# Attention scores as two-part fp32r products on the two halves of TensorE's array, masks split to the same halves, row maxima in pairs, four store buffers in the projections

## The chip, the cores and the metric

The kernel runs on one core of one Trainium2 chip. The metric is the device time of a run in microseconds (us); three runs of the kernel before took 1272.15, 1272.21 and 1281.34 us, and the median, 1272.21 us, is its time. A core has five engines with queues of their own: TensorE (PE; its weight loads are shown apart as PEld), VectorE (DVE), ScalarE (ACT), GpSimd (POOL) and SyncE (SP), which here issues most of the DMA transfers. They meet only at semaphores.

## The reference

The program is a small language model tower over 2 x 1024 tokens with hidden size 256: a token embedding, then two layers. What the change touches is the attention of both layers, 16 heads of 16 channels, causal:

```python
# layer 0
scores = jnp.einsum('bhqd,bhkd->bhqk', q, k) * hs ** (-0.5)
p = jax.nn.softplus(scores)
p = p * p
p = p * causal
attn = p / (jnp.sum(p, axis=-1, keepdims=True) + 1e-09)
# layer 1
score = jnp.einsum('bhnd,bhmd->bhnm', q, k) * scale
score = jnp.where(causal, score, -jnp.inf)
attn = jax.nn.softmax(score, axis=-1)
```

Around it stand layer norms, the projections to q, k and v and the one behind the attention, a mixture of eight experts in layer 0 and an MLP of 1024 hidden units in layer 1. All is in fp32.

## The kernel before, in words

The stages follow one another, each in a block of its own with a barrier between: embedding; for each layer the projections (`qkv_phase`), attention, output projection (`proj_phase`); experts behind layer 0, MLP behind layer 1.

**Projections.** For each of two batches there are eight units `u` (q or k, two halves of the features, two halves of 512 tokens). TensorE makes a unit as two fp32 matmuls of 512 columns (L415; the trace holds two records for each fp32 matmul) in one of two PSUM banks. ScalarE writes the high part in bf16 (L388), VectorE the rest, the middle and the low part (L368, L372, L374), and SyncE stores the three parts to the DRAM tensor `qk_parts` (L449). The parts lie in `splits`, which has two buffers: ScalarE waits until the store of the unit before the last has landed. TensorE waits for the first of VectorE's operations of the unit before the last. When the eight stores of batch 0 have landed, SyncE loads the first stack (L479), and then serves batch 1. Between the batches' units TensorE makes the v columns (L426).

**Stacks.** Four heads form a group, eight groups in all (`NG`). A stack holds q and k of four heads as six times 16 rows each (`Q_PARTS`, `K_PARTS`), so that one bf16 matmul over 96 rows adds up the six products of parts that matter. Three stacks are in turn in use.

**Attention.** Keys go in strips of 128 (`STRIPS`) against up to 512 queries, and each group has 20 steps (`UNITS`): two heads a step for strips of 384 or 512 columns, four heads for shorter ones. `pe_scores` makes the scores of a step (L512) and adds the causal mask on diagonal strips with one more matmul of 128 columns (L516). In layer 0 VectorE caps them (L674), ScalarE takes exp and ln (L661, L663), VectorE the maximum with the score (L684), GpSimd the square (L699). In layer 1 ScalarE takes exp (L1318) from one of two pairs of banks, so TensorE may be two steps ahead. Some steps later TensorE multiplies with the values (`pe_values`, L536), four heads at once, each on 32 columns of the array.

**Maxima.** Softmax needs each row's maximum first. `MAXES` lists 48 blocks of scores a group, again made by TensorE (L1269, masks L1272) in one of three banks, and VectorE reduces each (L1335). The maxima of the next group are made during the first 14 steps of a group. Then TensorE transposes them (L1278), VectorE splits them in three bf16 parts (L1348 to L1355), and SyncE writes these as three more rows into the stack (L1243), against rows of ones in k, before that group's first scores. The maxima of the first group stand alone at the start of the stage.

## Time and profile before

| what | value |
|---|---|
| median of three runs | 1272.21 us |
| the profiled execution | 1279.71 us, its span 1278.0 us |
| mean granted clock of TensorE | 0.844 |
| TensorE busy | 1012.2 us, 79% |
| VectorE busy | 850.3 us, 67% |
| ScalarE busy | 646.8 us, 51% |
| GpSimd busy | 430.7 us, 34% |
| stages, from | embedding 0, projections 62, softplus 134.9, output projection and experts 511, projections 757, softmax 825.6, output projection and MLP 1147 |

"Busy" is the share of the span in which at least one instruction of the engine is shown; a busy TensorE need not be at its peak. The granted clock is given as a share of 2.4 GHz: 1.00 is that level, 0.50 is 1.2 GHz, and a number between is a mix over the stretch. Idle time is shown with the instruction that ended it.

### The profile page before, as it was taken

To read this page: it belongs to the slowest core of one execution; us is meant where nothing else is said; L and a number is where in the kernel's file an instruction comes from. 1 tells how busy PE (TensorE), PEld (TensorE's weight loads), DVE (VectorE), ACT (ScalarE), POOL (GpSimd) and SP (SyncE) were. 2 spreads that over 40 slices of the span, in tenths; PEclk is the share of its full clock that TensorE was granted. 3 is DMA by queue.
4 is the path that set the end of the run, shared out by engine and by line. 5 is a ranking of instruction groups with operands and counts; after the bars stand their busy time and mean duration, and the time that the engine had idled before them with its cause. 6 is when DMAs were issued, how large, how long until landed. Compare 5 with 4: busy or idle time off the path is not lost. (4 is left out here: it accounts for less than half of the span.)

```text
span 1278.0 us, 17706 instructions
## 1 busy us (share of the span) xinstructions
PE 1012.2 (79%) x5617; PEld 516.7 (40%) x5617; DVE 850.3 (67%) x1561; ACT 646.8 (51%) x866; POOL 430.7 (34%) x337
## 2 busy tenths in 40 slices
PE   4877677677777776767999818789888988888999
PEld 4734322222221221653555414333343333337788
DVE  5384799998999998564555475587676666707422
ACT  2523788887888887212222213215544555563642
...
DMA packets 46748, 73.13 MB, mean 57 GB/s; under 512 B 8208, under 2 KB 28944, under 8 KB 46416
## 3 DMA queue, kind: packets, MB, share of 16 engines
...
q14 instruction: 31, 0.25, 0.1%
...
## 5 line engine op out<-in xcount | busy, mean ns | idle before, releaser
L512 PE MATMUL ps<-stacks 96*128 96x512 bf16 (+7 forms) x768 | 241.5, 389 | 105.6 <-DVE soft_probs L684 95.2
L699 POOL TENSOR_TENSOR soft_probs<-soft_probs 128x1024 f32<-128x1024 f32 (+2 forms) x160 | 274.5, 1722 | 94.1 <-DVE soft_probs L684 94.0
L1335 DVE TENSOR_REDUCE mx<-ps 128x1 f32<-128x512 f32 (+3 forms) x384 | 186.2, 549 | 68.7 <-PE ps L1272 54.4
L1318 ACT ACTIVATE probs<-ps 128x1024 f32<-128x1024 f32 (+2 forms) x160 | 147.4, 937 | 152.8 <-PE ps L516 89.3
L512 PEld LDWEIGHTS ps<-stacks 96*128 96x128 bf16 (+1 forms) x768 | 74.8, 108 | 285.3 <-DVE soft_probs L684 189.3
L684 DVE TENSOR_TENSOR soft_probs<-ps,soft 128x1024 f32<-128x1024 f32 (+2 forms) x160 | 177.8, 1112 | 18.3 <-ACT soft L663 16.9
L674 DVE TENSOR_SCALAR soft<-ps 128x1024 f32<-128x1024 f32 (+2 forms) x160 | 177.1, 1108 | 11.9 <-PE ps L516 6.9
L661 ACT ACTIVATE soft<-soft 128x1024 f32<-128x1024 f32 (+2 forms) x160 | 154.7, 967 | 53.6 <-DVE soft L674 50.8
L663 ACT ACTIVATE soft<-soft 128x1024 f32<-128x1024 f32 (+2 forms) x160 | 155.4, 972 | 5.1
L1269 PE MATMUL ps<-stacks 96*128 96x512 bf16 (+3 forms) x384 | 113.7, 356 | 19.9 <-DVE mx L1335 17.0
L536 PE MATMUL ps<-soft_probs,vg 128*32 128x512 f32 (+3 forms) x768 | 120.2, 710 | 10.4 <-ACT oT L544 5.3
L516 PE MATMUL ps<-mask_kq,identb 128*128 128x128 bf16 x512 | 113.6, 247 | 0.0
L536 PE MATMUL ps<-probs,vg 128*32 128x512 f32 (+3 forms) x768 | 81.5, 500 | 2.6 <-issue 2.6
L490 POOL COPY vg<-v_attn 128x512 f32<-128x512 f32 (+1 forms) x16 | 9.6, 609 | 216.9 <-PE ps L536 216.8
L415 PE MATMUL ps<-xT,wqkv_sb 128*128 128x512 f32 x128 | 67.8, 681 | 16.7 <-DVE rest L368 15.4
L1159 PE MATMUL ps<-ew,sx 128*128 x156 | 75.7, 609 | 0.3 <-issue 0.3
L1030 DVE TENSOR_SCALAR gc<-ps 128x512 f32<-128x512 f32 x39 | 27.0, 691 | 73.4 <-ACT sig L1087 73.4
L1269 PEld LDWEIGHTS ps<-stacks 96*128 96x128 bf16 x384 | 36.9, 100 | 72.8 <-DVE mx L1335 57.9
...
L1272 PE MATMUL ps<-mask_qk,identb 128*128 128x128 bf16 x256 | 57.7, 233 | 0.0
L516 PEld LDWEIGHTS ps<-mask_kq,identb 128*128 128x128 bf16 x512 | 56.4, 110 | 0.5
L388 ACT ACTIVATE splits<-ps 128x512 bf16<-128x512 f32 x32 | 19.1, 597 | 72.6 <-DMA qk_parts<-splits 45.0
...
## 6 DMA issues: line engine op xcount, KB each, us to landing
stacks<-qk_parts SPq DMA_DIRECT2D x192, 128.0 KB, 5.9
...
```

Source lines behind the costliest of these rows:

```text
L512: last = nc.tensor.matmul(ps[:, first_bank + bank, col:col + cols], stack[0:rows_, 1, j, i * P:(i + 1) * P], stack[0:rows_, 0, j, q0:q0 + ...
L516: last = nc.tensor.matmul(ps[:, first_bank + bank, col:col + P], identb[:], mask_kq[:], start=False, stop=True)
L536: last = nc.tensor.matmul(ps[32 * j:32 * j + 32, bank, 512 - cols:512], vg[:, i, j, :], prob(u)[:, half, col:col + cols], start=(i == 0), ...
L661: nc.scalar.activation(x, x, ACT.Exp).then_inc(e_done, 1)
L663: nc.scalar.activation(x, x, ACT.Ln, bias=1.0).then_inc(ln_done, 1)
L674: nc.vector.tensor_scalar(filled(soft[:, ring(i, s)], s), sc(i, s), CAP, None, ALU.min).then_inc(cap_done, 1)
L684: nc.vector.tensor_tensor(pr, sc(i, v), x, ALU.max).then_inc(mx_done, 1)
L699: nc.gpsimd.tensor_tensor(pr, pr, pr, ALU.mult).then_inc(sq_done, 1)
L1159: nc.tensor.matmul(ps[:, s % 2, :], sx[:, s % 2, k, :], ew[:, bass.ds(e, 1), k * 512:(k + 1) * 512], start=(k == 0), stop=False)
L1269: scores = nc.tensor.matmul(ps[:, bank, 0:keys], stacks[0:KR, i, 0, j, t * P:(t + 1) * P], stacks[0:KR, i, 1, j, k0:k0 + keys], start=True ...
L1318: nc.scalar.activation(filled(probs[:, s % NP], s), filled(ps[:, 2 * (s % 2):2 * (s % 2) + 2, :], s), ACT.Exp).then_inc(p_done, 1)
L1335: nc.vector.reduce_max(dst, ps[:, MAX_BANKS[w % 3], 0:keys], AX.X).then_inc(am_done, 1)
```

## The change

q and k are split in two parts, both in fp32r (a form of fp32 that TensorE takes in one pass), and three of the four products of parts are kept: 48 rows a head instead of 96. Two heads of a group then lie one above the other, at rows 0 and 64, and `pe_scores` issues two matmuls in turn, one for each half of the array's rows, into two banks. A mask is now two matmuls of 64 and 128 columns for each half. Maxima are made in pairs of heads with one wait before a pair and one release behind it. The rows of maxima become two parts for each half, four transfers for three. In the projections VectorE does one operation for three, and `splits` has four buffers, each of 512 KB for 384.

```diff
@@ -36,8 +36,8 @@
     HC = w1.shape[1]
     QC = T // 512
     CW = 4 * HD
-    KR = 6 * HD
-    Q_PARTS, K_PARTS = (0, 0, 0, 1, 1, 2), (0, 1, 2, 0, 1, 0)
+    KR = 3 * HD
+    Q_PARTS, K_PARTS = (0, 1, 0), (0, 0, 1)
 
...
@@ -365,14 +384,9 @@
                         for u in range(NF):
 
                             dve.wait_ge(qk_hi, 1 + NF * m + u + 1)
-                            nc.vector.scalar_tensor_tensor(rest[:, u % 2, :], ps[:, 4 + u % 2, :], factor(u),
-                                                           splits[:, u % 2, 0, :], ALU.mult,
-                                                           ALU.subtract).then_inc(qk_r, 1)
-                            dve.wait_ge(qk_r, 1 + NF * m + u + 1)
-                            nc.vector.tensor_copy(splits[:, u % 2, 1, :], rest[:, u % 2, :]).then_inc(qk_mid, 1)
-                            dve.wait_ge(qk_mid, 1 + NF * m + u + 1)
-                            nc.vector.tensor_tensor(splits[:, u % 2, 2, :], rest[:, u % 2, :], splits[:, u % 2, 1, :],
-                                                    ALU.subtract).then_inc(qk_lo, 1)
+                            nc.vector.scalar_tensor_tensor(splits[:, u % 4, 1, :], ps[:, 4 + u % 2, :], factor(u),
+                                                           splits[:, u % 4, 0, :].bitcast(F32), ALU.mult,
+                                                           ALU.subtract).then_inc(qk_lo, 1)
...
 
-                            act.wait_ge(qk_out[u % 2], 1 + 16 * (NF // 2 * m + u // 2))
-                            nc.scalar.activation(splits[:, u % 2, 0, :], ps[:, 4 + u % 2, :], ACT.Copy,
+                            act.wait_ge(qk_out[u % 4], 1 + 16 * (NF // 4 * m + u // 4))
+                            nc.scalar.activation(splits[:, u % 4, 0, :], ps[:, 4 + u % 2, :], ACT.Copy,
...
 
-                            pe.wait_ge(qk_r, 1 + max(NF * m + u - 1, 0))
...
-                                         splits[:, u % 2, :, :]).then_inc(qk_out[u % 2], 16)
-                        for x in range(2):
-                            sp.wait_ge(qk_out[x], 1 + 16 * NF // 2 * (m + 1))
+                                         splits[:, u % 4, :, :].bitcast(F32)).then_inc(qk_out[u % 4], 16)
+                        for x in range(4):
+                            sp.wait_ge(qk_out[x], 1 + 16 * NF // 4 * (m + 1))
                         if b == 0:
-
+                            if layer == 1:
+                                sp.wait_ge(ones_done, 1 + 2)
                             load_stack(sp, layer, 0, 0, stacks)
 
-                if layer == 0:
+                if layer == 1:
+                    @block.gpsimd
+                    def _(pool):
+                        pool.wait_ge(xn_done, 1 + TB * (n0 + 2))
+                        for h2 in range(2):
...
-                    src = scratch[layer, qk, part, bass.ds(it * CW, CW), :]
-                    sp.dma_start(stacks[r * HD:(r + 1) * HD, i, qk, :, :],
-                                 src.rearrange("(j d) t -> d j t", d=HD)).then_inc(stack_in[layer][i], 16)
+                    src = scratch[layer, qk, part, bass.ds(it * CW, CW), :].rearrange("(j h d) t -> h d j t", h=2, d=HD)
+                    for h2 in range(2):
+                        sp.dma_start(stacks[64 * h2 + r * HD:64 * h2 + (r + 1) * HD, i, qk, :, :].bitcast(F32),
+                                     src[h2]).then_inc(stack_in[layer][i], 16)
...
         def pe_scores(first_bank, u, stack, rows_):
             m, heads = UNITS[u]
             qc, i, cols = STRIPS[m]
             diag = i >= 4 * qc
             q0 = qc * 512 + 512 - cols
-            for j in heads:
-                bank, col = place(u, j)
-                last = nc.tensor.matmul(ps[:, first_bank + bank, col:col + cols],
-                                        stack[0:rows_, 1, j, i * P:(i + 1) * P], stack[0:rows_, 0, j, q0:q0 + cols],
-                                        start=True, stop=not diag)
+            for pair in (heads[n:n + 2] for n in range(0, len(heads), 2)):
+                for j in pair:
+                    bank, col = place(u, j)
+                    r0 = 64 * (j % 2)
+                    last = nc.tensor.matmul(ps[:, first_bank + bank, col:col + cols],
+                                            stack[r0:r0 + rows_, 1, j // 2, i * P:(i + 1) * P],
+                                            stack[r0:r0 + rows_, 0, j // 2, q0:q0 + cols], start=True, stop=not diag)
                 if diag:
-                    last = nc.tensor.matmul(ps[:, first_bank + bank, col:col + P], identb[:], mask_kq[:],
-                                            start=False, stop=True)
+                    spots = [ps[:, first_bank + place(u, j)[0], place(u, j)[1]:place(u, j)[1] + P] for j in pair]
+                    last = pe_masks(spots, mask2_kq, ((0, 64), (0, P)))
+            return last
+
+        def pe_masks(spots, mask, columns):
+
+            for v, (a, b) in enumerate(columns):
+                for half in range(2):
+                    r = slice(64 * half, 64 * half + 64)
+                    last = nc.tensor.matmul(spots[half][:, a:b], ident2[r, v, :], mask[r, v, a:b],
+                                            start=False, stop=(v == 1))
             return last
...
 
-        MAXES = [(j, t, k0, min(512, (t + 1) * P - k0)) for n in range(TB // 2) for j in range(4)
-                 for t in (n, TB - 1 - n) for k0 in range(0, (t + 1) * P, 512)]
+        MAXES = [(h2, jj, t, k0, min(512, (t + 1) * P - k0)) for n in range(TB // 2) for jj in range(2)
+                 for t in (n, TB - 1 - n) for k0 in range(0, (t + 1) * P, 512) for h2 in range(2)]
         NM = len(MAXES)
 
...
-            return range(NM * min(u, M_END) // M_END, NM * min(u + 1, M_END) // M_END)
+            return range(NM // 2 * min(u, M_END) // M_END * 2, NM // 2 * min(u + 1, M_END) // M_END * 2)
 
...
+                        for h2 in range(2):
+                            for x in range(2):
+                                row = 64 * h2 + KR + x
+                                sp.dma_start(stacks[row:row + 1, i, 0, :, :].bitcast(F32).rearrange(
+                                    "o j (t q) -> o (j t) q", q=P),
+                                             m_parts[2 * TB * h2:2 * TB * (h2 + 1), x, :].bitcast(F32)).then_inc(m_out, 16)
                     for it in range(1, 3):
                         load_stack(sp, 1, it, it, stacks)
 
-                    sp.wait_ge(ones_done, 1 + 1)
...
                     def maxes(n, i, units):
-                        for w in units:
-                            j, t, k0, keys = MAXES[w]
+                        for w in units[::2]:
+                            _, jj, t, k0, keys = MAXES[w]
+                            if w == 0 and not (isinstance(n, int) and n == 0):
+
+                                pe.wait_ge(m_step, 1 + 2 * (n - 1) + 2)
+
+                            pe.wait_ge(am_done, reach(NM * n + w - 1))
+                            banks = [MAX_BANKS[(w + h2) % 3] for h2 in range(2)]
                             diag = k0 + keys == (t + 1) * P
-                            if w == 0 and not (isinstance(n, int) and n == 0):
-
-                                pe.wait_ge(m_step, 1 + 4 * (n - 1) + 2)
-
-                            pe.wait_ge(am_done, reach(NM * n + w - 2))
-                            bank = MAX_BANKS[w % 3]
-                            scores = nc.tensor.matmul(ps[:, bank, 0:keys], stacks[0:KR, i, 0, j, t * P:(t + 1) * P],
-                                                      stacks[0:KR, i, 1, j, k0:k0 + keys], start=True, stop=not diag)
+                            for h2 in range(2):
+                                r0 = 64 * h2
+                                scores = nc.tensor.matmul(ps[:, banks[h2], 0:keys],
+                                                          stacks[r0:r0 + KR, i, 0, jj, t * P:(t + 1) * P],
+                                                          stacks[r0:r0 + KR, i, 1, jj, k0:k0 + keys],
+                                                          start=True, stop=not diag)
                             if diag:
-                                scores = nc.tensor.matmul(ps[:, bank, keys - P:keys], identb[:], mask_qk[:],
-                                                          start=False, stop=True)
-                            scores.then_inc(am_ps, 1)
+                                scores = pe_masks([ps[:, bank, keys - P:keys] for bank in banks], mask2_qk,
+                                                  ((0, P), (64, P)))
+                            scores.then_inc(am_ps, 2)
 
...
 
                         dve.wait_ge(mT_ps, 1 + n + 1)
 
-                        dve.wait_ge(m_out, 1 + 48 * n)
+                        dve.wait_ge(m_out, 1 + 64 * n)
                         src = ps[0:4 * TB, MAX_BANKS[0], 0:P]
                         nc.vector.tensor_scalar(m_parts[:, 0, :], src, -1.0, None, ALU.mult).then_inc(m_step, 1)
-                        dve.wait_ge(m_step, 1 + 4 * n + 1)
-                        nc.vector.scalar_tensor_tensor(m_rest[:], src, -1.0, m_parts[:, 0, :], ALU.mult,
-                                                       ALU.subtract).then_inc(m_step, 1)
-                        dve.wait_ge(m_step, 1 + 4 * n + 2)
-                        nc.vector.tensor_copy(m_parts[:, 1, :], m_rest[:]).then_inc(m_step, 1)
-                        dve.wait_ge(m_step, 1 + 4 * n + 3)
-                        nc.vector.tensor_tensor(m_parts[:, 2, :], m_rest[:], m_parts[:, 1, :],
-                                                ALU.subtract).then_inc(m_step, 1)
+                        dve.wait_ge(m_step, 1 + 2 * n + 1)
+                        nc.vector.scalar_tensor_tensor(m_parts[:, 1, :], src, -1.0, m_parts[:, 0, :].bitcast(F32),
+                                                       ALU.mult, ALU.subtract).then_inc(m_step, 1)
                     maxes(0, range(NM))
                     join(0)
```

In the table of numbers that `UNITS` and `MAXES` make, the diff does not show the order. TensorE at the start of the softmax stage, before (`stacks` are score matmuls, `mask_qk` masks, `am_done` counts reduced blocks):

```order
L1257 UNCONDITIONAL_BRANCH [waits barrier_Pool_Activation_PE_DVE_SP_release]
L1269 MATMUL ps<-stacks 128x128 [waits am_done,stack_in10]
L1272 MATMUL ps<-mask_qk,identb 128x128
L1269 MATMUL ps<-stacks 128x512 [waits am_done] x2
L1272 MATMUL ps<-mask_qk,identb 128x128
L1269 MATMUL ps<-stacks 128x128 [waits am_done]
L1272 MATMUL ps<-mask_qk,identb 128x128
L1269 MATMUL ps<-stacks 128x512 [waits am_done] x2
```

and of the changed kernel at the same place:

```order
L1291 UNCONDITIONAL_BRANCH [waits barrier_Pool_Activation_PE_DVE_SP_release]
L1305 MATMUL ps<-stacks 128x128 [waits am_done,stack_in10,halves_made]
L1305 MATMUL ps<-stacks 128x128
L548 MATMUL ps<-mask_qk,ident 128x128 x2
L548 MATMUL ps<-mask_qk,ident 128x64 x2
L1305 MATMUL ps<-stacks 128x512 [waits am_done]
L1305 MATMUL ps<-stacks 128x512
L1305 MATMUL ps<-stacks 128x512 [waits am_done]
L1305 MATMUL ps<-stacks 128x512
```

The wait that stood before every block stands before every second one, and a pair's masks are four matmuls for two.

SyncE's queue over the softmax stage, before (`qk_parts` to `stacks` is a stack load, `m_parts` to `stacks` the rows of maxima):

```order
L479 DMA stacks<-qk_parts 16x4x1024 x24
L1243 DMA stacks<-m_parts 1x32x128 x6
L479 DMA stacks<-qk_parts 16x4x1024 x12
L1243 DMA stacks<-m_parts 1x32x128 x3
L479 DMA stacks<-qk_parts 16x4x1024 x12
```

and of the changed kernel:

```order
L502 DMA stacks<-qk_parts 16x2x1024 x24
L1277 DMA stacks<-m_parts 1x16x128 x8
L502 DMA stacks<-qk_parts 16x2x1024 x12
L1277 DMA stacks<-m_parts 1x16x128 x4
L502 DMA stacks<-qk_parts 16x2x1024 x12
```

The order is the same; a group's maxima take four transfers, half as long each, and a stack load moves as many bytes in half as many pieces.

## Rows read from the trace of the kernel before

**Rows 1.** Busy time by stretch, one attention group each, first maxima: engines, clock, DMA.
```profile
...
core 0: us, PE busy (x) PEld busy (x) DVE busy (x) ACT busy (x) POOL busy (x), PEclk, DMA share, GB/s
229.00:276.00 47.00, 33.34 (x184) 10.00 (x184) 43.68 (x48) 39.55 (x43) 34.99 (x22) 0.71 0.25 36
825.60:837.00 11.40, 10.48 (x43) 3.64 (x43) 11.05 (x24) 1.15 (x1) 11.34 (x2) 0.62 1.00 139
837.00:849.10 12.10, 10.77 (x39) 3.55 (x38) 11.99 (x26) 0.00 (x0) 3.44 (x5) 0.50 1.00 130
890.00:927.00 37.00, 32.86 (x262) 14.22 (x261) 25.97 (x59) 19.23 (x22) 0.61 (x1) 1.00 0.32 41
1119.00:1144.00 25.00, 22.43 (x193) 8.36 (x195) 1.70 (x6) 18.72 (x22) 0.00 (x0) 1.00 0.00 1
...
```
**Rows 2.** Timeline of TensorE in both projections: start us, length, line, count, idle before.
```profile
...
73.17 9.38 PE L415 MATMUL ps<-xT,wqkv_sb 128*128 128x512 f32 x16 [0.69 <-ACT xT L315]
...
93.62 1.91 PE L332 MATMUL ps<-ident,xn 128*128 128x128 f32 x16
...
104.20 7.07 PE L415 MATMUL ps<-xT,wqkv_sb 128*128 128x512 f32 x16
...
125.75 1.89 PE L426 MATMUL ps<-wqkv_sb,xT 128*128 128x256 f32 x8
...
765.54 9.48 PE L415 MATMUL ps<-xT,wqkv_sb 128*128 128x512 f32 x16 [0.69 <-ACT xT L315]
...
785.07 1.91 PE L332 MATMUL ps<-ident,xn 128*128 128x128 f32 x16
...
795.45 7.07 PE L415 MATMUL ps<-xT,wqkv_sb 128*128 128x512 f32 x16
...
816.43 1.89 PE L426 MATMUL ps<-wqkv_sb,xT 128*128 128x256 f32 x8
...
```
**Rows 3.** Waits of ScalarE, and the stores of line 449 from issue to landing.
```profile
...
ACT splits L388 <- DMA qk_parts<-splits: 45.0, 20, 6.6
...
DMA to landing us min/median/max: 2.5/2.5/6.3
```
**Rows 4.** Groups by line and shape, whole run: count, busy us, mean ns.
```profile
...
L1269 PE MATMUL ps<-stacks 96*128 96x512 bf16 x192 | 76.5, 419 | 10.2 <-DVE mx L1335 9.1
...
L536 PE MATMUL ps<-probs,vg 128*32 128x512 f32 x384 | 50.9, 603 | 2.6 <-issue 2.6
...
L792 PE MATMUL ps<-mlp_x,w1T 128*128 128x512 f32 x192 | 47.3, 407 | 4.2 <-DVE mlp_x L323 4.2
...
L792 PEld LDWEIGHTS ps<-w2T,hT 128*128 128x128 f32 x384 | 46.5, 188 | 0.3
...
L1269 PEld LDWEIGHTS ps<-stacks 96*128 96x128 bf16 x384 | 36.9, 100 | 72.8 <-DVE mx L1335 57.9 <-issue 2.1
...
L368 DVE SCALAR_TENSOR_TENSOR rest<-ps,splits 128x512 f32<-128x512 f32 x32 | 22.1, 689 | 43.6 <-ACT splits L388 43.6
...
L388 ACT ACTIVATE splits<-ps 128x512 bf16<-128x512 f32 x32 | 19.1, 597 | 72.6 <-DMA qk_parts<-splits 45.0 <-PE ps L415 27.7
...
```
**Rows 5.** Timeline of VectorE over one softmax group with maxima.
```profile
...
927.40 2.90 DVE L1335 TENSOR_REDUCE mx<-ps 128x1 f32<-128x128 f32 x6 [4.10 <-PE ps L1272]
931.13 3.23 DVE L1335 TENSOR_REDUCE mx<-ps 128x1 f32<-128x128 f32 x7 [0.83 <-PE ps L1272]
...
956.13 0.17 DVE L1339 TENSOR_TENSOR mx<-mx 128x16 f32<-128x16 f32 x1
...
964.84 0.29 DVE L1335 TENSOR_REDUCE mx<-ps 128x1 f32<-128x128 f32 x1 [4.10 <-PE ps L1272]
```
**Rows 6.** Timeline at the group's end, and landing of the rows of maxima (line 1243).
```profile
...
924.52 0.59 SPq L1243 DMA_DIRECT2D stacks<-m_parts  x1
...
926.53 0.39 PE L512 MATMUL ps<-stacks 99*128 99x512 bf16 x1
...
DMA to landing us min/median/max: 1.7/1.9/1.9
```

70 lines of the change are left out of this document (42 added, 28 removed).

## The prediction

> **What bounds the kernel now.** I read the busy time by stretch first, because the kernel has stages with different limits. In one of the eight groups of the softplus attention (the stretch 229:276 of [rows 1]), VectorE is busy 43.68 of 47.00 us, and ScalarE and TensorE wait for it; TensorE's granted clock is 0.71, a mix of its two levels. In a group of the softmax attention (890:927) TensorE is busy 32.86 of 37.00 us at the 2.4 GHz level and VectorE 25.97. In the first block of maxima (825.6 to 849.1) VectorE is busy 11.05 of 11.40 and 11.99 of 12.10 us: it sets the pace, and the clock stands at 0.62 and then 0.50. So the three places where scores are made have different owners, and only one is TensorE's.
>
> Next the order in time on TensorE in the two projections [rows 2]. Sixteen records (four units of 512 tokens) take 7.07 us at full clock, 1.72 us a unit when the drain of the last is left out. Eight units should take 13.8 us, yet they last from 104.20 to 125.75, and from 795.45 to 816.43. The waits [rows 3] name the cause: ScalarE waits 45.0 us in 20 places for the stores out of the two split buffers; a store lands in 2.5 us, in 6.3 at worst, where it queues behind the first stack load.
>
> Last, VectorE within a softmax group [rows 5]: its maxima run from 927.40 to 956.13 with seven gaps of about 0.65 us (0.83 before 931.13), then nothing until 964.84, 8.7 us later. A gap stands where TensorE does value products and scores between two maxima, which three banks of maxima cover only in part.
>
> **The change part by part.**
>
> *Projections.* The low part is one VectorE operation in place of three, there are four buffers, and a store grows from 384 to 512 KB. Product, high part (0.6 on ScalarE [rows 4]), low part (0.69 [rows 4], or a little more for the wider output) fit in two banks: some 1.4 us of follow-up against 1.72 of matmul. TensorE then sets the pace. The first block starts with sixteen slow records (73.17, 9.38 us), ends them at 82.4 and needs 6.9 more: 89.3 for 93.62 now, 4.3 us won. The second block: 21.55 against 13.8, 7.8 won. In layer 1: 774.9 + 6.9 = 781.8 for 785.07, 3.3; and 20.98 against 13.8, 7.2. Sum **-22.6**. A unit is 512 KB in 1.72 us; a store of 384 KB lands in 2.5 us with its fixed part, and with four buffers a unit has 6.9 us until its buffer is needed again, above the worst landing. Bounds: -12 if the second blocks keep half of their stalls behind the stack load, -25 with the value products' waits gone too.
>
> *First block of maxima.* Now three units wait in three banks and VectorE always has one or two ready. In the new order a pair may start when the first unit of the pair before is reduced, and both its units are released together after the last mask. While a pair is made VectorE has only one unit left to reduce. 48 reductions take 23.0 us [rows 1], 0.48 each. A pair takes: the matmul 0.42 (L1269 in [rows 4]); a weight load of fp32r, 188 ns against 100 for bf16, so 0.09 more behind a wait, and up to 0.09 again for the other half; masks of 64 and 128 columns, 0.06 to 0.15 in two of three pairs. About 0.60 on average, and 1.0 at the 1.2 GHz level, where stream and load take twice as long. A pair costs 0.48 + 0.60 or 0.48 + 1.0: 24 pairs are 25.9 or 35.5 us. The clock was low here for most of the block with twice the columns to stream, so I take nearer the slow end: **+10** (bounds +3, where the loads of the halves overlap, and +14).
>
> *Seven groups with maxima, at full clock.* Scores and maxima stream half the columns. But the 28.7 us from first to last maximum are 24.2 of VectorE and 4.5 of gaps, and both remain: in a gap the value products stay as they are, and scores shrink by 0.2 us where all four heads of a short diagonal strip do not (twelve matmuls and loads for eight). Against that, two thirds of the 24 pairs follow another pair directly and lose 0.15 us each, 2.4 us. The tail of 8.7 us is a chain of its own [rows 6]: the third row of maxima is issued at 924.52 and lands 1.9 us later, 926.4, and the next group's scores start at 926.53. Two VectorE steps fewer (0.5 us) and one DMA more (0.6) leave it as long; I take 0.5 off for shorter scores. A group is 24.2 + 4.5 + 2.4 + 8.2 = 39.3 for 37.4 us (927.40 to 964.84), **+13** in seven. Bounds per group: -2 and +4.
>
> *The clock in those groups.* This decides the sign. In the group without maxima (1119:1144) TensorE works 22.43 of 25.00 us and the clock is 1.00; in softplus and in the first block it waits for VectorE every step and gets 0.71 to 0.50 [rows 1]. The new groups wait for VectorE more often than now and stream half as much between the waits, so they lie between these rows. At the slow level a group would be 24 pairs of 1.47 (35.3), 9 us more for the value products in the gaps, and 10.7 of tail, 55 us. Halfway between the two neighbours the slow level holds 28% of the time, and a group takes 1/(0.28/55 + 0.72/39.3) = 42.7 us: **+24** more in seven. Bounds: 0, and +54 at softplus's 0.71. By the Trainium skill (TensorE: Matmul & The Clock Gate, part 1) a block of hardware sets the clock by how busy TensorE has been of late; the trace agrees, in that the stages in which it waits for VectorE hold the low values, and it is this rule that speaks against halving its work.
>
> *Last group and projection after it.* No maxima; scores halve under ScalarE's 18.7 us: **-1.5**.
>
> *Switches of tile.* A 128-column transpose between half-array products needs the array reshaped twice. The nearest row is column tiles against full ones: value products of all heads overlap (384 in 50.9 us, 0.60 each [rows 4]) and the step into them costs about 0.09 us. Five a group, eight groups, partly under waits: **+2** (0 to +4). By the Trainium skill (TensorEngine Tiling (Array Packing), Key Properties) a change of tiling mode drains the engine; with no drain the term would be 0.
>
> *Softplus attention.* **0**: VectorE's two operations are unchanged and hide the scores. If VectorE had to wait for slower mask loads it would be +5; its waits for TensorE now, could they go, -5.
>
> *Nothing:* the 17 small constants on VectorE lie in its idle time before the weights land; the memset of ones moves under the projections, over before the stack load waits for it; two more waits on constants pass at once.
>
> **Sum:** -22.6 + 10 + 13 + 24 - 1.5 + 2 = +25. The profiled execution took 1279.7 us (span 1278.0), 7.5 above the median; the difference is carried over as it is: 1272.2 + 25 = **1297**.
>
> **The rivals.**
> *A, faster: the halves load and run side by side without loss.* Then a pair takes no longer than the reduction beside it, nothing is lost between pairs, a gap shrinks to 0.4, a group is 24.2 + 3.2 + 8.2 = 35.6 us, and the clock, with fewer waits, stays up. -22.6 + 3 - 12.6 - 2.5 = -35: **1237**. It decides where a pair, release to last mask, takes under about 0.48 us. For it: column tiles do overlap, 384 of 0.60 us in 50.9 us (L536 in [rows 4]). Against it: two fp32r loads of 188 ns. By the Trainium skill (TensorEngine Tiling, Key Properties) different tiles load and multiply in parallel, which gives this time; no row of this trace shows two row tiles.
> *B, clock holds, cover is lost:* -22.6 + 10 + 13 - 1.5 + 2 = +1: **1273**.
> *C, the clock falls as in softplus:* +54 for +24: **1327**. For it: the maxima block at 0.50.
> *D, the change doesn't do what it says:* the halves run one after the other. fp32r then costs 0.25 a matmul (L792, 192 in 47.3 us [rows 4]), a pair 0.8, groups +8 us, clock kept by the extra work: -22.6 + 12 + 56 = **1318**.
>
> **How the numbers follow.** Forecast (cover lost, clock partly down) 0.38, with a range of its own of 1275 to 1318; A 0.31; B 0.16; C 0.09; D 0.06. A measurement here tells 1% from no change: 1259.5 to 1284.9. Faster is A, 0.31; same is B and the lower edge of the forecast, 0.20; the rest is slower, 0.49. Signs are mixed, so the range spans them: 1230 (A with less left at the bottom) to 1335.
>
> **What would show it.** Projections: units 1.7 us apart, no wait of ScalarE for the stores. First block: over 30 us, VectorE waiting before each second reduction. A group of 42 to 43 us with a clock near 0.86; 1.00 and 39 is B, 35.6 is A, 0.71 and 47 is C. Pairs: starts a few ns apart, else D. Wrong if the projections win under 12 us, or if TensorE's clock stays up while its busy share falls.

## The result: 1357 us, 6.4% slower than before

Four runs of the changed kernel took 1355.87, 1357.35, 1357.42 and 1366.91 us, median 1357.38. Beside them the kernel before had a median of 1276.78. The ratio is 1.064, with a 95% interval of 1.059 to 1.069. The forecast was 1297 in a range of 1230 to 1335: the sign that was held likeliest came true, the size did not, and the time lies above the range.

The two profiled executions took 1279.71 and 1355.87 us (spans 1278.0 and 1354.1). I cut both spans at the same instructions:

| stage | before | after | measured | forecast |
|---|---|---|---|---|
| layer 0, first projection matmul to first softplus operation | 62.5 | 51.0 | -11.4 | -12.1 |
| softplus attention | 373.1 | 375.5 | +2.4 | 0 |
| layer 1, first projection matmul to first maximum | 60.4 | 49.4 | -11.0 | -10.5 |
| first block of maxima | 22.9 | 33.7 | +10.8 | +10 |
| seven groups with maxima | 263.5 | 352.8 | +89.3 | +13 +24 +2 |
| last group | 27.2 | 26.3 | -1.0 | -1.5 |
| everything else | | | -2.9 | 0 |
| sum | | | +76 | +25 |

One line holds the whole miss. (Stages that the change does not touch differ by 2 to 4 us between executions; the last line is no more than that. The +2.4 of softplus is small but comes back in other kernels, as told further down.)

The page of the changed kernel: the engines' busy time, the clock that TensorE was granted in 40 slices, and the groups that answer to the lines which the prediction used.

```profile
PE 1056.8 (78%) x6385; PEld 559.9 (41%) x6385; DVE 821.1 (61%) x1498; ACT 647.1 (48%) x866; POOL 431.7 (32%) x338
...
PEclk9998566556555658599996795586687655989999
...
L1374 DVE TENSOR_REDUCE mx<-ps 128x1 f32<-128x512 f32 (+3 forms) x384 | 195.9, 552 | 145.4 <-PE ps L548 95.9
L1357 ACT ACTIVATE probs<-ps 128x1024 f32<-128x1024 f32 (+2 forms) x160 | 146.7, 938 | 238.7 <-PE ps L535 121.0
...
L1305 PE MATMUL ps<-stacks 48*128 48x512 f32 (+3 forms) x384 | 107.9, 559 | 72.1 <-DVE mx L1374 70.9
L1305 PEld LDWEIGHTS ps<-stacks 48*128 48x128 f32 x384 | 48.5, 249 | 112.7 <-DVE mx L1374 110.7
```

VectorE and ScalarE work about as long as before (the reductions 195.9 us for 186.2, the exponentials 146.7 for 147.4), but they sit idle in front of that work for 145.4 and 238.7 us, and both wait for TensorE. A weight load of the maxima has a mean of 249 ns where [rows 4] has 100. In the clock row, slices 25 to 34 (812 to 1151 us) read 5586687655: the first is in the first block of maxima, the others are groups, and the groups that [rows 1] shows stood at 1.00.

Here it is by stretch, the first block of maxima and then the seven groups (columns as in [rows 1]: busy time of each engine with its count, clock, DMA):

```profile
805.90:839.60 33.70, 17.92 (x106) 8.76 (x106) 24.41 (x48) 0.70 (x1) 4.01 (x5) 0.55 0.63 94
846.20:895.90 49.70, 41.08 (x295) 20.02 (x295) 26.10 (x55) 18.86 (x22) 0.00 (x0) 0.55 0.02 4
895.90:945.20 49.30, 39.79 (x331) 17.93 (x329) 26.91 (x57) 19.53 (x23) 0.62 (x1) 0.72 0.26 35
945.20:996.30 51.10, 41.57 (x331) 18.06 (x329) 26.75 (x58) 19.52 (x23) 0.62 (x1) 0.70 0.23 32
996.30:1046.30 50.00, 37.57 (x331) 16.57 (x329) 26.79 (x58) 19.47 (x23) 0.62 (x1) 0.80 0.23 32
1046.30:1098.80 52.50, 43.64 (x331) 18.89 (x329) 26.89 (x57) 19.76 (x23) 0.62 (x1) 0.65 0.22 33
1098.80:1154.70 55.90, 47.48 (x331) 20.40 (x331) 26.94 (x57) 19.51 (x23) 0.62 (x1) 0.57 0.18 26
1154.70:1199.00 44.30, 34.90 (x325) 15.45 (x325) 26.75 (x57) 19.39 (x23) 0.00 (x0) 0.85 0.01 2
...
846.20:1199.00 352.80, 286.01 (x2263) 127.32 (x2263) 187.14 (x396) 136.04 (x154) 3.08 (x5) 0.68 0.17 24
```

The last line is all seven together: 50.4 us a group at a clock of 0.68. VectorE does 26 to 27 us in each, as in [rows 1]; TensorE takes 35 to 47 us for fewer columns than before, and the longer a group, the lower as a rule its clock. Two levels alone make these clocks, so 0.68 is 64% of the time at 1.2 GHz. (From the groups at 0.57 and 0.85, a group wholly at one level would be 59.8 or 39.9 us. That is an estimate from two rows; a third, the one at 0.80, lies 4 us off it.)

The two projections, in time order on TensorE:

```profile
77.08 10.57 PE L429 MATMUL ps<-xT,wqkv_sb 128*128 128x512 f32 x24 [1.35 <-DVE splits L387]
87.49 1.91 PE L352 MATMUL ps<-ident,xn 128*128 128x128 f32 x16
...
96.14 10.46 PE L429 MATMUL ps<-xT,wqkv_sb 128*128 128x512 f32 x24
109.25 5.40 PE L429 MATMUL ps<-xT,wqkv_sb 128*128 128x512 f32 x8 [2.64 <-DVE splits L387]
114.48 7.07 PE L440 MATMUL ps<-wqkv_sb,xT 128*128 128x256 f32 x32
...
756.55 16.45 PE L429 MATMUL ps<-xT,wqkv_sb 128*128 128x512 f32 x32 [0.69 <-ACT xT L335]
772.85 1.91 PE L352 MATMUL ps<-ident,xn 128*128 128x128 f32 x16
...
781.50 10.46 PE L429 MATMUL ps<-xT,wqkv_sb 128*128 128x512 f32 x24
793.96 3.70 PE L429 MATMUL ps<-xT,wqkv_sb 128*128 128x512 f32 x8 [2.00 <-DVE splits L387]
797.50 7.07 PE L440 MATMUL ps<-wqkv_sb,xT 128*128 128x256 f32 x32
```

In each second block six units (24 records) run through without a gap, in 10.46 us; then one stall of 2.64 or 2.00 us is left. What ScalarE's copies of the high part waited for, in all:

```profile
  PE ps L429: 39.9, 28
  DMA qk_parts<-splits: 8.6, 4
```

45.0 us in 20 places before [rows 3], 8.6 us in 4 now: behind the first stack load even four buffers run out.

### The profile page after: what moved, and what is told of

Same layout as the page of the kernel before. It is cut to its first block and busy times, and to the rows that moved or that the text cites. A ratio compares the mean times of both kernels' runs of the same rounds, so it can differ in the third digit from the quotient of the medians.

```text
span 1354.1 us, 19048 instructions
## 1 busy us (share of the span) xinstructions
PE 1056.8 (78%) x6385; PEld 559.9 (41%) x6385; DVE 821.1 (61%) x1498; ACT 647.1 (48%) x866; POOL 431.7 (32%) x338
## 5 line engine op out<-in xcount | busy, mean ns | idle before, releaser
L535 PE MATMUL ps<-stacks 48*128 48x512 f32 (+7 forms) x768 | 220.6, 586 | 100.8 <-DVE soft_probs L717 89.6
L1374 DVE TENSOR_REDUCE mx<-ps 128x1 f32<-128x512 f32 (+3 forms) x384 | 195.9, 552 | 145.4 <-PE ps L548 95.9
L1357 ACT ACTIVATE probs<-ps 128x1024 f32<-128x1024 f32 (+2 forms) x160 | 146.7, 938 | 238.7 <-PE ps L535 121.0
L535 PEld LDWEIGHTS ps<-stacks 48*128 48x128 f32 (+1 forms) x768 | 99.3, 255 | 282.2 <-DVE soft_probs L717 178.8
L1305 PE MATMUL ps<-stacks 48*128 48x512 f32 (+3 forms) x384 | 107.9, 559 | 72.1 <-DVE mx L1374 70.9
L568 PE MATMUL ps<-soft_probs,vg 128*32 128x512 f32 (+3 forms) x768 | 137.6, 807 | 11.0 <-ACT oT L576 6.7
L568 PE MATMUL ps<-probs,vg 128*32 128x512 f32 (+3 forms) x768 | 108.8, 652 | 0.9 <-issue 0.9
L1305 PEld LDWEIGHTS ps<-stacks 48*128 48x128 f32 x384 | 48.5, 249 | 112.7 <-DVE mx L1374 110.7
L548 PE MATMUL ps<-mask_kq,ident 64*128 64x64 bf16 (+1 forms) x1024 | 85.5, 254 | 0.0
L387 DVE SCALAR_TENSOR_TENSOR splits<-ps,splits 128x512 fp32r<-128x512 f32 x32 | 22.0, 690 | 57.0 <-ACT splits L402 57.0
L1464 POOL TENSOR_TENSOR h<-h,b_sb 128x256 f32 x16 | 14.4, 934 | 129.9 <-DVE mlp_xn L323 129.9
L953 POOL DMA_INDIRECT ffn_xn<-x_rows,gidx x39 | 37.8, 970 | 51.8 <-DVE gidx L1049 40.3
```

What stands on the lines that cost most here:

```text
L535: last = nc.tensor.matmul(ps[:, first_bank + bank, col:col + cols], stack[r0:r0 + rows_, 1, j // 2, i * P:(i + 1) * P], stack[r0:r0 + rows ...
L548: last = nc.tensor.matmul(spots[half][:, a:b], ident2[r, v, :], mask[r, v, a:b], start=False, stop=(v == 1))
L568: last = nc.tensor.matmul(ps[32 * j:32 * j + 32, bank, 512 - cols:512], vg[:, i, j, :], prob(u)[:, half, col:col + cols], start=(i == 0), ...
L1305: scores = nc.tensor.matmul(ps[:, banks[h2], 0:keys], stacks[r0:r0 + KR, i, 0, jj, t * P:(t + 1) * P], stacks[r0:r0 + KR, i, 1, jj, k0:k0 ...
L1357: nc.scalar.activation(filled(probs[:, s % NP], s), filled(ps[:, 2 * (s % 2):2 * (s % 2) + 2, :], s), ACT.Exp).then_inc(p_done, 1)
L1374: nc.vector.reduce_max(dst, ps[:, MAX_BANKS[w % 3], 0:keys], AX.X).then_inc(am_done, 1)
```

## The experiments

Each was timed against the kernel before on the same chip, and ratios are to that kernel. Line numbers in fences are those of the kernel named.

### Four buffers alone

```diff
-                splits = sb(f"splits{layer}", [P, 2, 3, 512], BF16, scope=scope)
+                splits = sb(f"splits{layer}", [P, 4, 3, 512], BF16, scope=scope)
-                            act.wait_ge(qk_out[u % 2], 1 + 16 * (NF // 2 * m + u // 2))
+                            act.wait_ge(qk_out[u % 4], 1 + 16 * (NF // 4 * m + u // 4))
```

> The kernel before with one edit: four store buffers in the two projections in place of two, the three bf16 parts and all else as they were. Theory (the stores out of two buffers hold the projections up, and this part of the change is worth what the projections of the changed kernel show): VectorE's three operations of a unit take 0.69 + 0.46 + 0.72 = 1.87 us against 1.72 of TensorE, so eight units take 15 us; the four projection blocks win some 4, 6, 3 and 5 us, in all -18 +-3: 1258 us, ratio 0.984 to 0.988. Rival (the one VectorE operation in place of three did it, not the buffers): under -5 us, 1272 or more.

Measured: 1257.01 us, ratio 0.984 (0.979 to 0.989). The projections took 51.1 and 49.6 us against 62.5 and 60.4 before, and 51.0 and 49.4 in the changed kernel. That is 22.2 us of span, and it is the buffers': the shorter VectorE chain adds little (in the six kernels here with the fp32r projections these two stages take 47.6 to 52.2 and 45.5 to 49.4 us, 2.6 us less in the mean than with the buffers alone). ScalarE's wait for the stores falls to 7.5 us in all:

```profile
L388 ACT ACTIVATE splits<-ps 128x512 bf16<-128x512 f32 x32 | 19.1, 597 | 48.9 <-PE ps L415 41.4 <-DMA qk_parts<-splits 7.5
```

This kernel beats both others, and computes what the kernel before does, in the same three bf16 parts.

### The cover of the maxima, and TensorE's work doubled

In the changed kernel, the maxima are waited for and released one unit at a time (both heads still on their own halves):

```diff
-                        for w in units[::2]:
-                            pe.wait_ge(am_done, reach(NM * n + w - 1))
-                            scores.then_inc(am_ps, 2)
+                        for w in units:
+                            pe.wait_ge(am_done, reach(NM * n + w - 2))
+                            scores.then_inc(am_ps, 1)
```

> The changed kernel, with the maxima waited for and released unit by unit, as before the change; products, masks (each half's own two) and all else stay. Theory 1 (the pairs cost the cover, and with it also the clock): first block of maxima back from 33.7 to 24 to 26 us, groups from 50.2 to 40 to 43 with the clock at 0.9: 1295 us, ratio 1.015. Theory 2 (the halved columns alone pull the clock down, whatever the waits): first block 26 to 30, groups 47 to 50 with the clock at 0.7: 1330 to 1350, ratio 1.045 to 1.06.

Measured: 1329.19 us, ratio 1.036 (1.032 to 1.039). The first block of maxima falls from 33.7 to 25.2 us: VectorE is now busy almost throughout.

```profile
801.10:826.30 25.20, 23.98 (x106) 15.42 (x105) 23.28 (x48) 0.71 (x1) 4.02 (x5) 0.56 0.93 126
```

But the groups stay at 49.4 us with the clock at 0.66. So the lost cover is what the first block paid, and it is little of what the groups paid: the first theory holds for the block and falls for the groups. Two reservations. The edit also puts each head's masks right behind its own product, so the two halves work side by side less (TensorE is busy 316.8 us of the groups for 286.0). And the profiled execution took 1339.53 us, 10 more than the median of the runs; if all of that lay in the groups, a group would be 1.5 us shorter.

The other way round, more work for TensorE and no wait less:

```diff
-                for j in pair:
+                for n, j in [(n, j) for n in range(times) for j in pair]:
```

> The changed kernel, with each pair of score products of the softmax attention issued twice into the same place (same result). It adds TensorE work and takes no wait away. Theory (the groups got long because TensorE, with half the columns to stream, was granted the slow level for 63% of the time): the clock in the groups rises from 0.69 to 0.9 or more and a group falls from 50.2 to 40 to 43 us in spite of the added 20 pairs of products; about 1300 us, ratio to before 1.02. Rival (the lost cover of the maxima or the dearer weight loads made them long, and the clock only follows): the added work comes on top, groups of 52 to 55 us, 1370 to 1390 us, ratio 1.07 to 1.09.

Measured: 1352.21 us, ratio 1.056 (1.049 to 1.062). The clock of the groups rose from 0.68 to 0.77, and their mean length stayed at 50.4 us. Neither number is the theory's nor the rival's. The added pairs of products were paid for by the better clock, and no more: the clock does answer to TensorE's work, but that is not where most of the 13 us a group lie.

### The kernel before, with fewer columns

```diff
-                                                      stacks[0:KR, i, 1, j, k0:k0 + keys], start=True, stop=not diag)
+                                                      stacks[0:KR, i, 1, j, k0 + keys - some:k0 + keys], start=True, stop=not diag)
```

with `some = max(P, keys // 2)` in the first kernel and 128 in the second, and the same for the scores.

> The kernel before, with the products of maxima and scores in the softmax attention over half the columns (128 at least); waits, masks, weight loads, three bf16 parts and the work of the other engines stay. It leaves out half of these scores, and the exponent is scaled so that it stays finite. Theory (fewer columns alone pull the clock down): less work, and yet the clock of the groups falls from 1.00 to 0.6 to 0.8 and a group grows from 37.4 to 45 or more: 1325 us, ratio 1.035 or more. Rival (cover and loads of the halves are the cause): clock 1.00, groups 34 to 37 us: 1250 to 1275, ratio at most 1.00.

Measured: 1262.47 us, ratio 0.989 (0.986 to 0.992); groups of 35.9 us at 0.95.

> The kernel before, with every product of maxima and scores in the softmax attention over 128 columns, fewer in all than in the changed kernel (20480 with the masks for a group, against 24576); weight loads, masks, waits, bf16 stay. It leaves out most of the scores and scales the exponent. Theory that columns alone decide: the clock falls to 0.7 or below, and the groups last 40 us or more in spite of the work left out. Rival (columns are not it, the type or the halves are): clock 0.9 to 1.0, groups of 33 to 36 us, 1250 us, ratio 0.97 to 0.99.

Measured: 1268.43 us, ratio 0.992 (0.989 to 0.995); groups of 37.0 us at 0.85.

```profile
850.10:1109.20 259.10, 200.31 (x1822) 96.23 (x1819) 179.84 (x410) 135.28 (x154) 3.08 (x5) 0.85 0.22 32
```

Here TensorE streams less than in the changed kernel, and its groups are still no longer than before. Fewer columns do cost clock, 0.98 to 0.95 to 0.85, but they do not make 0.68 and do not make long groups. The theory that halving the columns is the whole story, one of the two reasons on which the forecast's clock term was built, falls.

### The type of the parts

The changed kernel with bf16 in place of fp32r. Columns, rows, waits and the order of instructions are equal; the bytes of the stores, of the stack loads and of the rows of maxima are halved with the type:

```diff
-                splits = sb(f"splits{layer}", [P, 4, 2, 512], F32R, scope=scope)
+                splits = sb(f"splits{layer}", [P, 4, 2, 512], BF16, scope=scope)
-                stacks = sb(f"stacks{layer}", [P, 3, 2, 2, T], F32R, scope=scope)
+                stacks = sb(f"stacks{layer}", [P, 3, 2, 2, T], BF16, scope=scope)
```

> The changed kernel with two bf16 parts in place of two fp32r parts (the stacks, the split buffers, the maxima's rows): 48 rows a head, the same halves, columns, masks and waits. It leaves out the low bits of the scores. The theory that fp32r is the cause (dearer weight loads, a busier array, or both, pull the clock down): the clock of the seven groups goes from 0.69 to 0.9 or more, and a group from 50.4 to 37 to 42 us; softplus's clock from 0.56 to its old 0.68; 1275 us, ratio 1.00 to 1.02. Theory that the halves of the array are the cause (two products at once, in whatever type): clock 0.65 to 0.75, groups 47 to 51 us, 1340 us, ratio 1.04 to 1.06.

Measured: 1285.23 us, ratio 1.006 (1.003 to 1.008). This is the run that decides: a group falls from 50.4 to 42.3 us, and the clock rises from 0.68 to 0.80. That is neither theory to the number: the clock stays below the first one's 0.9, and softplus's is 0.59, not its old 0.68. So fp32r is the larger part, and something is left to the halves.

```profile
830.90:1127.30 296.40, 217.89 (x2265) 81.24 (x2262) 183.62 (x396) 135.12 (x154) 3.07 (x5) 0.80 0.06 15
```

TensorE is busy 218 us in place of 286 in the seven groups, its weight loads 81 in place of 127. The transfers are not the cause: in the seven groups TensorE and its weight loads wait 0.9 us in all for them in the changed kernel and 3.8 us here, and the kernel before moves 32 GB/s in its groups at a clock of 0.98, where the changed one moves 24. Where the difference sits can be read instruction by instruction. The same step, a pair of 384 columns and its masks after a wait for a reduction, first in the changed kernel, at full clock:

```profile
905.53 0.19 PEld L1305 LDWEIGHTS ps<-stacks 48*128 48x128 f32 x2 [0.43 <-DVE mx L1374]
905.53 0.45 PE L1305 MATMUL ps<-stacks 48*128 48x384 f32 x2 [0.29 <-DVE mx L1374]
905.82 0.12 PEld L548 LDWEIGHTS ps<-mask_qk,ident 64*128 64x128 bf16 x4
905.82 0.26 PE L548 MATMUL ps<-mask_qk,ident 64*128 64x128 bf16 x4
```

and with bf16 parts, also at full clock:

```profile
927.41 0.10 PEld L1305 LDWEIGHTS ps<-stacks 48*128 48x128 bf16 x2 [0.54 <-DVE mx L1374]
927.41 0.34 PE L1305 MATMUL ps<-stacks 48*128 48x384 bf16 x2 [0.39 <-DVE mx L1374]
927.42 0.26 PEld L548 LDWEIGHTS ps<-mask_qk,ident 64*128 64x128 bf16 x4
927.58 0.25 PE L548 MATMUL ps<-mask_qk,ident 64*128 64x128 bf16 x4
```

From the pair's start to the masks' is 0.285 us with fp32r and 0.172 with bf16 (0.29 and 0.17 in the rows; the third digit is from the single records). The masks' load starts 0.01 us after the bf16 pair, hidden under it, and 0.29 us after the fp32r pair, when that has streamed. At the slow level the same step takes 0.49 us, and 0.295 in bf16 (840.46 to 840.75 us in that kernel). With fp32r:

```profile
857.25 0.29 PEld L1305 LDWEIGHTS ps<-stacks 48*128 48x128 f32 x2
857.25 0.69 PE L1305 MATMUL ps<-stacks 48*128 48x384 f32 x2
...
857.74 0.18 PEld L548 LDWEIGHTS ps<-mask_qk,ident 64*128 64x128 bf16 x4 [0.20 <-issue]
```

So a pair of fp32r products costs 0.11 us more at full clock and 0.19 more at 1.2 GHz. A group has 48 pairs (24 of maxima, 24 of scores): 5.4 to 9.4 us if all paid it in full, which is an upper estimate; 8.1 is what the type was worth. By the Trainium skill (TensorE: Matmul & The Clock Gate, Weight-path perf modes — Fast Weight Load (FWL) and DoubleRow) the fast way of loading weights is not used for FP32 operands; the loads agree, 0.19 us for fp32r at full clock and 0.29 at 1.2 GHz, against 0.09 to 0.10 for bf16 at both levels.

### The remedies together

Each kernel below joins edits already shown.

> The changed kernel with two bf16 parts (as in the run before, which leaves out the low bits), and with the maxima waited for and released unit by unit. Theory (of the 13 us that a group lost, 8 are fp32r and the other 5 are the cover that the pairs cost, in waits and through the clock): first block of maxima 23 us in place of 29.5, groups from 42.3 to 37 us or less, clock 0.95: 1242 us, ratio 0.97. Rival (the other 5 us are the halved columns, which cost the clock whatever the waits): groups of 40 to 42 us, clock 0.8 or less, 1262 to 1275 us, ratio 0.99 to 1.00.

Measured: 1271.11 us, ratio 0.991 (0.987 to 0.994); first block 24.0 us, groups 41.7 at 0.78. The rival, for the groups and for the time.

> The changed kernel with two bf16 parts, and each pair of score products of the softmax attention issued twice. Theory (halved columns cost the clock): clock from 0.80 to 0.9 or more, groups from 42.3 down to 39 to 41 us in spite of 20 us-tenths of added products each: 1265 to 1275 us. Rival (the pairs' waits cost it, columns don't matter): clock 0.8, groups of 44 to 46 us by the added work, 1300 to 1310 us.

Measured: 1281.33 us, ratio 1.002 (1.000 to 1.005); groups 41.9 at 0.88. The clock is the theory's, the length is not: again the added work and the better clock cancel.

> The changed kernel with fp32r as it is, maxima waited for unit by unit, and each pair of score products of the softmax attention issued twice: both remedies without the change of type. Theory (the bare fp32r loads are the largest part of what the groups lost, and neither remedy touches them): groups of 46 to 50 us, clock 0.7 to 0.8, 1320 us, ratio 1.03. Rival (the columns and waits are the cause, the type only shifts the clock a little): groups of 40 to 43, 1280 us, ratio 1.00.

Measured: 1332.59 us, ratio 1.042 (1.036 to 1.047); groups 47.8 at 0.81. The theory: neither remedy touches what the type costs.

> The changed kernel with two bf16 parts (low bits left out), maxima waited for unit by unit, and each pair of score products of the softmax attention issued twice. Theory (the clock and the cover are separate costs, and both remedies add): first block of maxima 24 us, groups 38 to 40 with the clock at 0.95, 1250 us, ratio 0.98. Rival (what is left is the halves themselves): groups 41 to 43 as with either remedy alone, 1268 us, ratio 0.99.

Measured: 1271.63 us, ratio 0.995 (0.991 to 0.998); groups 40.7 at 0.90. The groups lie between the two, 0.7 us above the theory's and 0.3 below the rival's; the time is nearer to the rival's.

With these, eight kernels and the kernel before make a table (mean of seven groups in the profiled execution, the clock over the same stretch; a profiled execution lies up to 10 us from the median of its kernel, so differences of 1 to 1.5 us a group are not firm):

| parts | maxima | score products | first block | group | clock |
|---|---|---|---|---|---|
| fp32r | pairs | once (the change) | 33.7 | 50.4 | 0.68 |
| fp32r | units | once | 25.2 | 49.4 | 0.66 |
| fp32r | pairs | twice | 34.0 | 50.4 | 0.77 |
| fp32r | units | twice | 25.4 | 47.8 | 0.81 |
| bf16 | pairs | once | 29.5 | 42.3 | 0.80 |
| bf16 | units | once | 24.0 | 41.7 | 0.78 |
| bf16 | pairs | twice | 29.5 | 41.9 | 0.88 |
| bf16 | units | twice | 24.1 | 40.7 | 0.90 |
| three bf16 parts, whole array (before) | units | once | 22.9 | 37.6 | 0.98 |

Read down in pairs of rows: the type is worth 7.1 to 8.5 us a group in all four comparisons, and 0.09 to 0.12 of the clock. Waits by unit are worth 0.6 to 2.6 us a group, and 5.5 to 8.5 us in the first block. Doubled score products raise the clock by 0.08 to 0.15 and leave a group as it was or up to 1.6 us shorter; in the medians they are worth -5 to +3 us of the whole kernel.

How long a group is with the clock at 1.00 throughout, one row each for the last of the seven with fp32r, units, twice, and for one with bf16, units, twice:

```profile
1132.90:1173.90 41.00, 36.57 (x373) 20.14 (x373) 25.63 (x57) 19.51 (x23) 0.00 (x0) 1.00 0.01 2
```

```profile
993.60:1031.70 38.10, 31.90 (x379) 14.64 (x377) 25.57 (x58) 19.50 (x23) 0.62 (x1) 1.00 0.08 21
```

At full clock the halves in bf16 are thus within 1 us of the 37.4 of before, and fp32r adds 2.9. These kernels have 72 pairs of products a group, so 0.11 us for each would be 8 us: at full clock most of the bare loads fall where TensorE would wait anyway. Of the 7.1 us that the type costs in the mean here, more than half comes with the slow level, where fp32r spends more of its time (clock 0.81 for 0.90).

### Pairs without halves

The kernel before with its maxima in pairs (edit as above, reversed):

> The kernel before, with the maxima of the softmax attention waited for and released in pairs; bf16, whole tiles, all columns stay. It prices the lost cover alone. A pair then takes two products of 0.22 and one or two masks, 0.55, against one reduction of 0.48: first block of maxima from 23 to 28 to 33 us. Theory (the lost cover costs waits in the groups too): groups from 37.6 to 40 to 42 us with the clock below 0.95: 1300 to 1315 us, ratio 1.02 to 1.03. Rival (in the groups TensorE has other work meanwhile): groups of 37.5 to 39 us, 1280 to 1295 us.

Measured: 1340.19 us, ratio 1.046 (1.041 to 1.052).

```profile
821.40:859.10 37.70, 21.92 (x77) 7.06 (x77) 24.51 (x48) 0.61 (x1) 14.24 (x6) 0.52 0.55 84
907.40:950.10 42.70, 33.90 (x266) 14.12 (x265) 27.27 (x59) 19.57 (x23) 0.62 (x1) 1.00 0.29 38
```

First block 37.7 us for 22.9; a group 42.7 us for 37.4 with the clock at 1.00. Both are beyond the expectation. Lost cover costs 5.3 us a group when the two products of a pair follow one another, and at the same clock: TensorE's busy time (33.90 us) is nearly that of before (33.26). Over all seven groups the mean is 44.1 us at 0.95 for 37.6 at 0.98, so the waits cost a little clock as well. With the two side by side on the halves the same waits cost 0.6 to 2.6.

### Rows at work, and the array's reshaping

```diff
-                            scores = nc.tensor.matmul(ps[:, bank, 0:keys], stacks[0:KR, i, 0, j, t * P:(t + 1) * P],
+                            scores = nc.tensor.matmul(ps[:, bank, 0:keys], stacks[0:48, i, 0, j, t * P:(t + 1) * P],
```

> The kernel before, with 48 of the 96 rows (for the scores 48 of 99) in the products of the softmax attention; columns, masks, waits, bf16 and whole tiles stay. It leaves out half of the partial products and the row of maxima, and scales the exponent so that it stays finite. Theory that the rows at work count for the clock: it falls from 0.98 to 0.7, and a group from 37.4 grows to 43 to 50 us; 1325 to 1360 us. Rival (rows don't count): clock 0.98, group 37.4, 1277 us, ratio 1.00.

Measured: 1538.98 us, ratio 1.206 (1.200 to 1.211), far beyond what was expected of either theory: groups of 71.6 us.

```profile
855.40:1356.40 501.00, 494.82 (x1818) 133.41 (x1816) 196.28 (x410) 138.70 (x154) 3.08 (x5) 0.50 0.12 17
```

Two things lie in it. The timeline shows one: products of 48 rows and masks of 128 rows in turn, 128 columns each.

```profile
1000.01 0.29 PE L516 MATMUL ps<-mask_kq,identb 128*128 128x128 bf16 x1
1000.23 0.29 PE L512 MATMUL ps<-stacks 48*128 48x128 bf16 x1
1000.45 0.29 PE L516 MATMUL ps<-mask_kq,identb 128*128 128x128 bf16 x1
```

They start 0.22 us apart, and 128 columns at 1.2 GHz are 0.107, so each change between 48 rows and the whole array seems to cost 0.11 us; the next run tests it. The other is the clock, 0.50 with TensorE busy 494.82 of 501.00 us. To part them, the masks went to 64 rows as well:

```diff
-                                scores = nc.tensor.matmul(ps[:, bank, keys - P:keys], identb[:], mask_qk[:],
+                                scores = nc.tensor.matmul(ps[:, bank, keys - P:keys], identb[0:64], mask_qk[0:64],
```

> The kernel before with 48 rows in the products of the softmax attention, as in an earlier run, and now with the masks on 64 rows too, so that no product of the whole array stands between them. It leaves out half of the partial products, half of each mask and the row of maxima. Theory 1 (the array's reshaping around each mask, 0.11 us each, made the groups of that run 73 us and slow): clock back to 0.9 or more, groups of 37 to 40 us, 1290 us. Theory 2 (products on half of the rows do not keep the clock up): clock 0.50 to 0.6, groups of 57 to 62 us (73 less 128 changes of 0.11), 1430 us, ratio 1.12.

Measured: 1444.83 us, ratio 1.130 (1.124 to 1.136); groups of 59.0 us, as the second theory had it. Here a product follows a mask after 0.11 us, the bare stream:

```profile
1000.48 0.31 PE L1272 MATMUL ps<-mask_qk,identb 64*128 64x128 bf16 x1
1000.59 0.84 PE L1269 MATMUL ps<-stacks 48*128 48x512 bf16 x2
...
860.00:1272.80 412.80, 405.85 (x1818) 154.12 (x1817) 188.05 (x410) 138.95 (x154) 3.08 (x5) 0.50 0.15 20
```

The reshaping was worth 12.6 us a group. Without it TensorE is nearly as busy (98% for 99%), does the instructions of the kernel before with the same columns on half the rows, and is granted 1.2 GHz from end to end, where the kernel before has 0.98.

The same cost, put into the changed kernel by giving it whole-array masks:

```diff
-                                scores = pe_masks([ps[:, bank, keys - P:keys] for bank in banks], mask2_qk,
-                                                  ((0, P), (64, P)))
+                                scores = whole_masks([ps[:, bank, keys - P:keys] for bank in banks], mask_qk)
```

> The changed kernel, with the masks of the softmax attention as before the change: one product of the whole array and 128 columns for each head, in place of four in the halves for two heads. It adds 64 columns to each masked pair and a change between halves and whole array on either side. Theory that the clock follows how much of the array's time is filled: clock 0.75 to 0.85, groups of 46 to 49 us, 1330 us. Theory that each change between halves and whole array costs time: groups of 53 us or more, 1375 us. Rival (neither matters): 50 us, 1355.

Measured: 1448.20 us, ratio 1.129 (1.123 to 1.136); groups of 61.7 us at 0.56. The second theory, and more than it said. The masks split to the halves are what keeps this design from being worse still.

Last, both heads of a pair on the lower half, one after the other:

```diff
-                                r0 = 64 * h2
+                                r0 = 0
```

> The changed kernel, with both products of a pair, and their masks, on the lower half of the array, so one after the other (softmax attention only). It computes the even heads twice and leaves out the odd ones. It says what the halves side by side are worth and which load is left bare. If the 0.12 us (0.17 at the slow level) above the stream of a 512-column pair come from each fp32r load in a half, a pair now takes 2 x 0.34 = 0.67 us at full clock, and groups 60 us or more, 1420 us. If they come from the two loads meeting, a pair takes 2 x 0.24 = 0.49 at full clock, more columns hold the clock up, and groups take 45 to 52 us, 1320 to 1365 us.

Measured: 1587.66 us, ratio 1.241 (1.237 to 1.244).

```profile
853.90:1400.70 546.80, 494.14 (x2262) 274.22 (x2263) 187.84 (x396) 138.45 (x153) 3.08 (x5) 0.50 0.10 16
```

Groups of 78.1 us, the clock at 0.50 throughout. Two 512-column products start a median of 0.592 us apart (217 times; 60 of them 0.43, which is the bare stream at this level), the same 0.59 as from a pair on both halves to what follows it. So the load is left bare by one half alone as well; it isn't the meeting of two loads. The times that I gave were for the full clock, which this kernel never had.

## Why the prediction was right or wrong, step by step

**Projections, -22.6 forecast, -22.4 measured, the parts less good than the sum.** First blocks: 16.1 us forecast in layer 0, 15.5 measured (72.0 to 87.5); in layer 1, 3.2 won for 3.3. The second blocks did not fall to 13.8 us. They took 18.3 and 16.0, because each keeps a stall behind the stack load: 8.2 won for 15.0 forecast. The transposes and value products between the blocks, which I had left at nothing and put only into the bound, gave 3.7 us (8.65 us a layer for 10.58 and 10.38), and the way from the last value products to the next stage some 2.4. Two errors of 6 to 7 us cancelled: that the sum fits is luck. That the fix was the buffers, as the waits for the stores [rows 3] said, is shown by the kernel with the buffers alone.

**First block of maxima, +10 forecast, +10.8 measured.** The mechanism, cover lost by waiting in pairs, is shown: by unit waits it goes from 33.7 back to 25.2, 2.3 us above the kernel before. VectorE waits before each pair, as the timeline of the changed kernel has it:

```profile
819.62 1.29 DVE L1374 TENSOR_REDUCE mx<-ps 128x1 f32<-128x512 f32 x2 [0.56 <-PE ps L1305]
820.37 0.29 PEld L1305 LDWEIGHTS ps<-stacks 48*128 48x128 f32 x2 [1.30 <-DVE mx L1374]
820.37 0.69 PE L1305 MATMUL ps<-stacks 48*128 48x384 f32 x2 [0.79 <-DVE mx L1374]
...
820.86 0.39 PE L548 MATMUL ps<-mask_qk,ident 64*128 64x128 bf16 x4
821.28 1.02 DVE L1374 TENSOR_REDUCE mx<-ps 128x1 f32<-128x384 f32 x2 [0.37 <-PE ps L548]
```

TensorE starts when the first of two reductions is done (820.37), and VectorE, out of work at 820.91, sits until 821.28. The next pair starts at 821.89, 1.52 us after this one, for the 1.47 that I reckoned at the slow level. (One reason in that figure was wrong: the stream takes twice as long there, but an fp32r load takes 0.29 us for 0.19.)

**Seven groups at full clock, 39.3 forecast.** The changed kernel has no group wholly at full clock. The nearest are 41.0 us (fp32r, units, twice the score products) and the estimate of 39.9 above. The term was about right; in the group of 41.0 the maxima take 31.4 us from first to last for the 31.1 forecast, and what lies behind them 9.5 for 8.2.

**The clock in those groups, +24 forecast: this is the step that failed.** I put the slow level at 28% of the time, halfway between [rows 1]'s softplus and last groups, and a slow group at 55 us. It had 64%, and a slow group is near 60. With my two lengths and 64%, a group would have been 1/(0.64/55 + 0.36/39.3) = 48.1 us; the share of slow time is 5.4 of the 7.7 us that each group missed, the lengths the other 2.3. Interpolating was the fault: it took the fall of the clock as a matter of half the columns and more waits alone. In the kernel before, fewer columns give 0.95 and 0.85, pairs of waits 0.95; in the halves with bf16 parts, where both come together, it is 0.80. The forecast's 0.86 needed no more than that; the 0.68 needed fp32r. What I left out was in [rows 4] already, the fp32r load at 188 ns against 100: I charged it to pairs of maxima, in the first block and in the slow group's 1.47, nowhere to the 24 pairs of scores, where it stands bare too, and nowhere to the share of slow time. The type alone gives 8 us a group, 56 us in seven, and 0.12 of the clock. With bf16 parts the groups take 42.3 us, for the 42.7 of the forecast, and the whole kernel 1285, inside the forecast's own range; the agreement is close in part by luck, as 0.80 is 40% of slow time and not 28%. So the excess over the forecast is fp32r in a half of the array.

What is shown is that the type does it and that the bare load is there. How the type lowers the clock is not shown: in the two kernels that show a group at full clock it costs 2.9 us there, of 7.1 in the mean, and no run had fp32r with a hidden load in the halves. Nor is it separated what keeps the halves in bf16 at 0.78 to 0.90 where the kernel before has 0.98. Fewer columns and waits in pairs each lower the clock a little in runs of their own; 48 rows for 96, with all columns, bring it to 0.50. That the rows are what counts is argued from this, not shown.

By the Trainium skill (TensorE: Matmul & The Clock Gate, part 1), cited ahead for the fall, the clock follows how busy TensorE has been. The traces agree for the changed kernel (busy 81% of the groups at 0.68, where the kernel before has 89% at 0.98) and for doubled products (0.68 to 0.77). They do not agree where the busy row of a profile is taken alone: 98% busy with 48 rows is granted 0.50, 89% busy with 96 rows 0.98; there the measurement decides.

**Last group, -1.5 forecast, -1.0 measured.** Right.

**Switches of tile, +2.** Nothing at the value products, which are tiles of their own in both kernels: from the first of eight to the score product behind them is 1.00 us now (907.15 to 908.15) and in the kernel before (871.67 to 872.67). What the transposes cost was not measured by itself. The price of a switch that isn't there already, 0.11 us, is shown by the runs with 48 rows. By the Trainium skill (TensorEngine Tiling (Array Packing), Key Properties) a change of mode drains the engine; the trace agrees where rows change, at 0.11 us each.

**Softplus, 0.** +2.4 us, though the clock fell from 0.68 to 0.56: VectorE hides nearly all of it, as the row of [rows 1] with 43.68 of 47.00 us said. The 2.4 us look real: the six kernels with fp32r halves take 375.5 to 376.4 us here, the four with bf16 halves 372.0 to 372.9, and those on the whole array 372.3 to 373.5 but for one of 375.2.

**The rivals.** A (halves without loss, 1237): the loads and products of a pair do start together, within 4 ns, so its mechanism is there, but its price is not: the pair above takes 0.91 us from its start to VectorE's next reduction (820.37 to 821.28, at the slow level), and one at full clock 0.55 us to the end of its masks (905.53 to 906.08), where the rival needed 0.48. B: the clock did not hold. C came nearest, 1327 at softplus's old 0.71; even 0.71 was above what came. D is out by the 4 ns.
